# Attention and FFN block on 8 cores: transposed rows laid out tile by tile, stores of the FFN rows placed behind the weight sums, a fourth staging buffer

### What does this kernel compute?

```python
def reference(x, w_qkv, w_proj, w1, b1, w2, b2):       # x: (4, 2048, 2048) float32
    xn = layernorm(x)
    return x + attn(xn, w_qkv, w_proj) + ffn(xn, w1, b1, w2, b2)

def act_quant(x):                     # int8 grid, one scale for each row
    s = 127.0 / clip(max(abs(x), axis=-1), 1e-05)
    return clip(round(x * s), -128, 127) / s

def weight_quant(w):                  # ternary, one scale for the whole tensor
    s = 1.0 / clip(mean(abs(w)), 1e-05)
    return clip(round(w * s), -1, 1) / s

def attn(xn, w_qkv, w_proj):          # 16 heads of 128, causal
    q, k, v = split(act_quant(xn) @ weight_quant(w_qkv).T)
    out = softmax(mask(q @ k.T * 128 ** -0.5)) @ v
    return act_quant(out) @ weight_quant(w_proj).T

def ffn(xn, w1, b1, w2, b2):          # 2048 -> 8192 -> 2048
    h = gelu(act_quant(layernorm(xn)) @ weight_quant(w1).T + b1)
    return act_quant(layernorm(h)) @ weight_quant(w2).T + b2
```

### What was edited?

- `xqT`, which held 16 column blocks of all 2048 rows, now holds each row tile's 16 blocks side by side (tile `t` at `t * C`). Evictions write it contiguously, and the units of `q` and `k` read 4 runs of 128 at a stride of `C` or `2 * C`.
- The eight `xq1T` tiles have a buffer each (before: two in turn). Their stores to `xf_d`, which ran between the loads of the row ring, come behind sum 45, among the loads of row tiles 12 to 15. The buffers of two of them are those of ternary pieces 4 and 5, two others those of the first group's `q`, and the rest lie in space that others take later; `x_evac`, `tern_half` and ScalarE wait for the stores.
- The row ring has five buffers (before: six).
- Piece 3 is staged in a buffer of its own (`ss[0]`), behind sum 43; before, it waited for the reading of piece 1.
- The scale arithmetic (`qs`, `dqv`) comes behind the first ternary piece, TensorE no longer waits for it, and the first units' evictions, row statistics and pieces stand in another order on VectorE and ScalarE.

```diff
--- before.py
+++ after.py
@@ -123,7 +123,7 @@
 
 def stage(n):
 
-    return n % 3 if n < 3 or n >= SW else n % 2
+    return 3 if n == 3 else n % 3 if n < 3 or n >= SW else n % 2
 
 
 def stage_before(n):
@@ -257,13 +257,14 @@
     ws = [at(f"ws{i}", 2048, F32, 152 + 8 * i) for i in range(3)]
     ss = [at(f"ss{i}", 2048, F32, (176, 184, 168)[i]) for i in range(3)]
     os_ = [at(f"os{i}", NT * 256, BF16, 192 + 4 * i) for i in range(2)]
-    xring = [at(f"xring{i}", C, F32, (64, 72, 80, 88, 96, 192)[i]) for i in range(6)]
-    xlate = [at(f"xlate{i}", C, F32, (72, 96, 192, 184)[i]) for i in range(4)]
-    xs = [xring[n % 6] for n in range(12)] + xlate
+    wl = ws + [ss[0]]
+    xring = [at(f"xring{i}", C, F32, (64, 72, 88, 96, 192)[i]) for i in range(5)]
+    xlate = [at(f"xlate{i}", C, F32, (96, 192, 72, 184)[i]) for i in range(4)]
+    xs = [xring[n % 5] for n in range(12)] + xlate
     xqb = [at(f"xqb{i}", C, BF16, 104 + 4 * i) for i in range(2)]
     yf = [at(f"yf{i}", C, F32, (112, 128)[i]) for i in range(2)]
     xq1 = [at(f"xq1_{i}", C, BF16, 136 + 4 * i) for i in range(2)]
-    xq1T = [at(f"xq1T{i}", C, BF16, 144 + 4 * i) for i in range(2)]
+    xq1T = [at(f"xq1T{i}", C, BF16, (80, 84, 144, 148, 36, 44, 52, 60)[i]) for i in range(NT)]
     xf = [at(f"xf{t}", C, BF16, 4 * t) for t in range(NT)]
     wr = [at(f"wr{i}", CC * 512, F8, (128, 48)[i]) for i in range(2)]
     wi = [at(f"wi{i}", 2048, I32, 152 + 8 * i) for i in range(3)]
@@ -311,10 +312,10 @@
     ld_const = sig("ld_const")
     ld_x = ring("ld_x", 8)
     ld_sum = ring("ld_sum", 5)
-    ld_w = ring("ld_w", 3)
+    ld_w = ring("ld_w", 4)
     ld_sum2 = ring("ld_sum2", 3)
     ld_sum3 = ring("ld_sum3", 2)
-    st_xf = ring("st_xf", 2)
+    st_xf = ring("st_xf", 8)
     ld_xf = ring("ld_xf", 8)
     st_o = ring("st_o", 2)
     ld_b1 = ring("ld_b1", 2)
@@ -399,20 +400,22 @@
                 s.dma_start(out=dst[:, :], in_=wa[(n + 3) % NA, :, :]).then_inc(ld_sum.sem(n), 16)
 
             def load_piece(n):
-                m = stage_before(n)
-                s.wait_ge(v_tern.sem, v_tern.at(("read", m, 1) if m < NA or m in ROUND16 else (m, 1)))
-                if stage_before(n) == 2:
-                    s.wait_ge(a_sum.sem, a_sum.at(NA + NS1 - 1))
-                s.dma_start(out=ws[stage(n)][:, :], in_=piece_src(n)).then_inc(ld_w.sem(stage(n)), 16)
+                if n == 3:
+                    s.wait_ge(a_sum.sem, a_sum.at(43))
+                else:
+                    m = stage_before(n)
+                    s.wait_ge(v_tern.sem, v_tern.at(("read", m, 1) if m < NA or m in ROUND16 else (m, 1)))
+                    if m == 2:
+                        s.wait_ge(a_sum.sem, a_sum.at(NA + NS1 - 1))
+                s.dma_start(out=wl[stage(n)][:, :], in_=piece_src(n)).then_inc(ld_w.sem(stage(n)), 16)
 
             for n in range(3, NA):
                 load_piece(n)
             for n in range(NA, NA + 7):
                 load_piece(n)
             s.wait_ge(p_u.sem, p_u.at((7, 19)))
-            s.wait_ge(st_xf.sem(6), st_xf.full(6))
-            s.wait_ge(st_xf.sem(7), st_xf.full(7))
             for t in range(NT):
+                s.wait_ge(st_xf.sem(t), st_xf.full(t))
                 s.dma_start(out=xf[t][:, :], in_=xf_d[t, :, :]).then_inc(ld_xf.sem(t), 16)
             for n in range(NA + 7, NA + 88):
                 load_piece(n)
@@ -427,23 +430,24 @@
 
             def store_xf(i):
                 g.wait_ge(v_xT.sem, v_xT.at((i // 2, 2 + i % 2, 1)))
-                g.dma_start(out=xf_d[i, :, :], in_=xq1T[i % 2][:, :]).then_inc(st_xf.sem(i), 16)
-
-            for n in range(6):
+                g.dma_start(out=xf_d[i, :, :], in_=xq1T[i][:, :]).then_inc(st_xf.sem(i), 16)
+
+            for n in range(5):
                 load_x(n)
-            for n in range(6, 12):
-                g.wait_ge(v_xq.sem, v_xq.at(((n - 6) // 2, n % 2)))
+            for n in range(5, 12):
+                g.wait_ge(v_xq.sem, v_xq.at(divmod(n - 5, 2)))
                 load_x(n)
-                if n % 2 == 1:
-                    store_xf(n - 7)
-                    store_xf(n - 6)
-            store_xf(6)
-            store_xf(7)
             g.wait_ge(a_sum.sem, a_sum.at(45))
-            for n, last in ((12, (3, 1)), (13, (5, 0)), (14, (5, 1))):
-                g.wait_ge(v_xq.sem, v_xq.at(last))
-                load_x(n)
+            g.wait_ge(v_xq.sem, v_xq.at((4, 1)))
+            load_x(12)
+            load_x(13)
+            store_xf(0)
+            store_xf(1)
+            g.wait_ge(v_xq.sem, v_xq.at((5, 1)))
+            load_x(14)
             load_x(15)
+            for i in range(2, 8):
+                store_xf(i)
 
             def store_o(gr):
                 g.wait_ge(a_o.sem, a_o.at(16 * gr + 15))
@@ -452,7 +456,7 @@
 
             for n in range(NS1):
                 if n == 0:
-                    g.wait_ge(a_sum.sem, a_sum.at(43))
+                    g.wait_ge(v_tern.sem, v_tern.at(("read", 3, 1)))
                 elif n == 1:
                     g.wait_ge(v_xq.sem, v_xq.at((7, 1)))
                 elif n == 2:
@@ -593,6 +597,8 @@
                         v.wait_ge(p_w2.sem, p_w2.at(m - 8))
                 if h == 0 and n >= 3:
                     v.wait_ge(ld_w.sem(stage(n)), stage_full(n))
+                if h == 0 and n in (4, 5):
+                    v.wait_ge(st_xf.sem(n - 2), st_xf.full(n - 2))
                 if n < NA:
                     near = wqn[n % 6][:, lo:hi]
                 elif n in ROUND16:
@@ -601,7 +607,7 @@
                         v.wait_ge(v_tern.sem, v_tern.at((n - 1, h)))
                 else:
                     near = wi[stage(n)][:, lo:hi]
-                v.tensor_scalar(near, ws[stage(n)][:, lo:hi], wsc[:, 4 + col:5 + col], 1.0, ALU.mult,
+                v.tensor_scalar(near, wl[stage(n)][:, lo:hi], wsc[:, 4 + col:5 + col], 1.0, ALU.mult,
                                 ALU.min).then_inc(v_tern.sem, v_tern.up(("read", n, h)))
                 v.wait_ge(v_tern.sem, v_tern.n)
                 if n < NA:
@@ -658,12 +664,13 @@
                     v.tensor_tensor(ve[:, c + 4:c + 6], ve[:, c + 2:c + 4], mv[:, 4 * k + 1:4 * k + 4:2],
                                     ALU.mult).then_inc(v_small.sem, v_small.up(("xst", k)))
 
+            def x_max(n):
+                v.wait_ge(a_x.sem, a_x.at(("xc", n)))
+                v.tensor_reduce(aa[:, n:n + 1], xs[n][:, :], op=ALU.max, axis=AX,
+                                apply_absolute_value=True).then_inc(v_small.sem, v_small.up())
+
             def x_scale(k):
                 c = 2 * k
-                for j in range(2):
-                    v.wait_ge(a_x.sem, a_x.at(("xc", 2 * k + j)))
-                    v.tensor_reduce(aa[:, c + j:c + j + 1], xs[2 * k + j][:, :], op=ALU.max, axis=AX,
-                                    apply_absolute_value=True).then_inc(v_small.sem, v_small.up())
                 v.reciprocal(both(rc, k), both(sds, k)).then_inc(v_small.sem, v_small.up())
                 v.wait_ge(v_small.sem, v_small.n)
                 v.tensor_tensor(aa[:, c:c + 2], aa[:, c:c + 2], rc[:, c:c + 2],
@@ -704,12 +711,13 @@
 
             def x_evac(k):
                 for j in kinds(k):
-                    if j >= 2 and k >= 1:
-                        v.wait_ge(st_xf.sem(2 * k + j - 4), st_xf.full(2 * k + j - 4))
+                    if k >= 6:
+                        v.wait_ge(st_xf.sem(2 * k + j - 8), st_xf.full(2 * k + j - 8))
                     for hh in range(2):
                         v.wait_ge(p_xT.sem, p_xT.at((k, j, hh)))
-                        dst = (xq1T[j - 2][:, hh * 1024:(hh + 1) * 1024] if j >= 2 else
-                               bass.AP(xqT, hh * 8 * TALL + tiles(k)[j] * P, [[CC * TALL, P], [TALL, 8], [1, P]]))
+                        lo = tiles(k)[j % 2] * C + hh * 1024
+                        dst = (xq1T[2 * k + j - 2][:, hh * 1024:(hh + 1) * 1024] if j >= 2 else
+                               xqT[:, lo:lo + 1024])
                         v.tensor_copy(dst, xT[xbank(k, j, hh) % 5][:, :]).then_inc(
                             v_xT.sem, v_xT.up((k, j, hh)))
 
@@ -732,6 +740,8 @@
                 if k >= 2:
                     x_quant(k - 2)
                 if 1 <= k <= 6:
+                    x_max(2 * k - 2)
+                    x_max(2 * k - 1)
                     x_scale(k - 1)
                     bck_diag(k - 1)
                 if k < 6:
@@ -741,15 +751,6 @@
                     bck_evac(k - 2)
             wscale_sum(0, 0, NA)
             wscale_fin(0, scp[:, 0:1], 3.0 * C * C, 1.0e-5)
-            v.tensor_tensor(wsc[:, 16:17], wsc[:, 0:1], wsc[:, 0:1], ALU.mult).then_inc(v_small.sem, v_small.up())
-            v.wait_ge(v_small.sem, v_small.n)
-            v.tensor_scalar(qs[:, 0:8], amq[:, 0:8], wsc[:, 16:17], SCALE, ALU.mult,
-                            ALU.mult).then_inc(v_small.sem, v_small.up())
-            v.tensor_scalar(dqv[:, 0:16:2], amq[:, 0:8], wsc[:, 0:1], None,
```

(59 more changed lines are left out.)

### What did one profiled run look like?

The page is one execution under the profiler, slowest core; times in us unless marked ns, Lnnn a source line. Parts: engine busy times, 40 slices in busy tenths (PEclk is TensorE's granted clock), DMA queues, the critical chain, the costliest instruction groups (busy, mean ns, idle before and its releaser), DMA issues.

```text
span 2137.8 us, 36008 instructions; the slowest of 8 cores (2126.3 to 2137.8 us)
## 1 busy us (share of the span) xinstructions
PE 1879.8 (88%) x11992; PEld 1051.2 (49%) x11992; DVE 1368.4 (64%) x2238; ACT 1079.9 (51%) x1629; POOL 371.6 (17%) x528
## 2 busy tenths in 40 slices
PE   0320799999999999999889999999899999999997
PEld 0220365756666665757444444444355444444443
DVE  3881746555555555555768999878877496556551
ACT  4987236767666776766565666654288600000000
POOL 0100001011110101110002222222111155233240
PEclk9665899999999999999999999999999999999999
DMA  9999546776777776776537777775699687566531
GB/s 310 326 324 323 174 150 224 260 272 234 273 258 255 249 268 247 267 263 217 209 103 247 265 273 272 274 261 204 208 303 290 201 269 242 189 221 200 203 134 40
DMA packets 84981, 507.93 MB, mean 238 GB/s; under 512 B 11968, under 2 KB 12224, under 8 KB 33984
## 3 DMA queue, kind: packets, MB, share of 16 engines
q1 hardware_dynamic: 35712, 252.89, 34.8%
q0 software_dynamic: 44480, 235.96, 31.3%
q10 hardware_dynamic: 4608, 16.78, 2.8%
HBM read 463.63 MB, written 41.94 MB: 236 GB/s over the span
## 4 chain that ended last, share of the span: by engine, by line
PE 76%; DMA 9%; DVE 6%; issue 5%; ACT 4%; ACTq 0%; DVEq 0%; SPq 0%; POOL 0%; POOLq 0%
PE bk L1486 21%; PE bk L1379 17%; PE ac L1303 9%; PE ac L1289 8%; DMA ws<-wa 8%; PE bk L1462 5%; PE ac L1296 4%; PE tp L1344 3%; PE op L1357 3%; PE sp L1320 2%; PE ac L1379 2%; PE bt L1436 1%; DVE mx L771 1%; DMA ss<-w 1%; ACT ws L1033 1%
## 5 line engine op out<-in xcount | busy, mean ns | idle before, releaser
L1486 PE MATMUL bk<-w2q,hqT 128*128 128x512 fp8e4 x2048 | 450.4, 381 | 5.1 <-DVE ao L1016 5.1
L1379 PE MATMUL bk<-wr,xf 128*128 128x512 fp8e4 x1792 | 388.5, 379 | 0.0
L1486 PEld LDWEIGHTS bk<-w2q,hqT 128*128 128x128 bf16 x2048 | 200.8, 98 | 251.2 <-issue 16.4
L1033 ACT ACTIVATE ss<-ss 128x2048 f32<-128x2048 f32 x144 | 274.7, 1909 | 24.5 <-DMA ss<-wa 14.5
L1111 ACT ACTIVATE pr<-sp,nb,qs 128x2048 bf16<-128x2048 f32 (+7 forms) x128 | 167.9, 1312 | 224.6 <-DVE nb L774 224.5
L1379 PEld LDWEIGHTS bk<-wr,xf 128*128 128x128 bf16 x1792 | 175.1, 98 | 209.1 <-issue 0.2
L604 DVE TENSOR_SCALAR wi<-ws,wsc 128x1024 int32<-128x1024 f32 x176 | 166.9, 948 | 124.8 <-PE bk L1486 122.6
L1303 PE MATMUL ac<-wq,xqT 128*128 128x256 bf16 x2048 | 233.0, 274 | 4.8 <-ACT qT L1095 3.1
L1289 PE MATMUL ac<-xqT,wq 128*128 128x512 bf16 x1024 | 232.8, 382 | 4.5 <-DVE wq L608 4.4
L771 DVE TENSOR_REDUCE mx<-sp 128x1 f32<-128x2048 f32 (+7 forms) x128 | 173.6, 1356 | 72.2 <-PE sp L1321 71.5
L1303 PEld LDWEIGHTS ac<-wq,xqT 128*128 128x128 bf16 x2048 | 199.1, 98 | 29.0 <-issue 5.6
(11 more groups left out here) (156 smaller groups left out, 2367.8 us busy)
## 6 DMA issues: line engine op xcount, KB each, us to landing
ws<-w SPq DMA_DIRECT2D x128, 1024.0 KB, 6.3
ss<-w POOLq DMA_DIRECT2D x110, 1024.0 KB, 7.4
ws<-wa SPq DMA_DIRECT2D x75, 1024.0 KB, 8.7
ss<-wa SPq DMA_DIRECT2D x18, 1024.0 KB, 14.0
sz<-w POOLq DMA_DIRECT2D x18, 1024.0 KB, 7.7
ss<-wp POOLq DMA_DIRECT2D x16, 1024.0 KB, 7.3
h_d<-hr POOLq DMA_DIRECT2D x128, 128.0 KB, 5.3
ws<-wp SPq DMA_DIRECT2D x16, 1024.0 KB, 7.0
```

The lines of the kernel that those rows point to most:

```text
L1033: a.activation(buf[:, :], buf[:, :], AF.Abs, accum_out=cs[:, n:n + 1]).then_inc(a_sum.sem, a_sum.up(n))
L1379: m = te.matmul(acc[:, :], xf[t][:, cc * P:(cc + 1) * P], wr[f % 2][:, cc * 512:(cc + 1) * 512], start=(cc == 0), stop=(cc == CC - 1))
L1486: m = te.matmul(bk[t][:, :], hqT[q][t][:, (fc % 16) * P:(fc % 16 + 1) * P], w2q[n % 8][:, e * 512:(e + 1) * 512], start=(fc == 0), stop=(f ...
```

### How long did it take before?

| what | us |
|---|---|
| time, median of 3 runs | 2142.51 (2142.01 to 2145.15) |
| profiled execution, its own time: span of the slowest core (2) | 2137.8 |
| spans of the eight cores | 2126.3 to 2137.8 |
| TensorE busy | 1879.8 (88% of the span) |
| VectorE busy | 1368.4 (64%) |
| ScalarE busy | 1079.9 (51%) |
| GpSimd busy | 371.6 (17%) |

### Did it help?

Run time went down by 1.3%.

| kernel | us, median | ratio to the kernel before | 95% interval |
|---|---|---|---|
| before | 2142.26 | | |
| after | 2114.07 | 0.9871 | 0.9854 to 0.9889 |

The kernel is about 28 us faster.

What follows compares the result with a forecast made beforehand. Transfers were taken to limit the weight-sum stage in the first 310 us, the kernel otherwise waiting on TensorE. Gains of 9 us there and 11 us behind the sum made 20, taken as 19: 2123.5 us, range 2114 to 2136.

Steps and rivals of the forecast that it cites:

- the two places: The weight-sum stage, limited by transfers, 9 us gained; and the stretch behind the sum up to the first scores, 11 us.
- the deduction made for the smaller row ring: Weight-sum stage: five row buffers ask late for a pair's second row tile, taking a fifth or more of the stores' gain.
- the second term: Behind the sum: own staging and new order give 10.5 us, moved scale arithmetic about 1 us; put at 11 us.
- The stores' term: Weight-sum stage: eight 512 KB stores leave, 4.2 MB at 321 to 346 GB/s, 12 to 13 us, put at 9 us.
- the feared round: VectorE's round for a row pair: second tile requested about 10 us ahead of use, its load taking 14.8 us in the median.
- The term behind the sum: TensorE's waits of 5.47 and 3.12 us and a unit near 2 us slow mostly go, plus about 1 us arithmetic: 11 us.
- The claim that the late stores are harmless: Behind the sum: stores share transfers with row tiles and pieces five and six, wanted only some 30 us later.
- The layout costs nothing: TensorE's reads of the transposed rows: the new address pattern should cost it nothing.

### Why was the prediction right in direction and short in size?

The forecast was 2123.5 us (2114 to 2136), 19 us faster; the kernel took 2114.07, 28 us faster, inside that range by 0.07 us, which is luck. The direction and the two places held, and so did the mechanism of each gain. What did not hold is the deduction made for the smaller row ring, and the second term left out waits that stood in the trace.

**The main cause is in two halves.** First, 4.2 MB of stores left a stage that the transfers bound. With only the stores put back among the first row loads, the kernel took 2125.2 us and the sum of the weights ended at 211.8 us instead of 199.4: 12.4 us. Second, the own staging of the fourth weight piece and the new order of the first units' work on VectorE and ScalarE together made the stretch from that sum to the first scores 11.7 us shorter (with the stores early, 85.19 us with both undone and 73.45 with both). TensorE is busy for 9 tenths and more of nearly everything behind that, so the shift reaches the end: the first scores come 25.9 us earlier, the mean span of the cores is 24.9 us shorter.

**The stores' term.** The prediction took 12 to 13 us for the stores, which the experiment confirms (12.4), and then gave back a fifth or more of it, down to 9, for a ring of five row buffers instead of six. This step failed. With the stores early and the ring of five, the sum ended at 211.8 to 212.3 us in three kernels, against 211.0 in the kernel before: ring, layout and own buffers together cost 0.8 to 1.3 us, not 3 to 4. Two things were wrong in it. A stall of VectorE was counted as time of the stage: with the stores put back alone, VectorE waited 22.4 us for row loads in the mean of the cores, 10 us more than before the change, and the sum ended 0.8 us later, because the transfers stayed at a share of 0.96 and above meanwhile. And the latency was read under the load that the change takes away: a row load took 14.8 us in the median in the kernel before and 14.4 with the stores put back, but 11.3 in the kernel after, where VectorE waits for row loads hardly longer than before (13.0 against 12.4 us) and the load of the feared round cost 1.34 us. The late stores with a ring of six were not run, so what the ring costs in the kernel after is not known by itself. The row work was even done 9.8 us earlier (151.2 us instead of 161.0), and ScalarE, which now is full in every stretch from 52 to 124 us, is idle for less of the stage. In the kernel before the last of these stretches read (core 2; cores 3, 5 and 7 have 21.09 to 23.45 us of ScalarE there)

```profile
100.00:124.00 24.00, 8.01 (x68) 6.79 (x68) 22.88 (x40) 20.44 (x18) 2.30 (x4) 0.61 0.99 323
```

(busy us of PE, PEld, DVE, ACT and POOL behind the length), with 20.44 us of ScalarE, where the kernel after has 23.91. The Trainium skill (HBM Reference, Specifications (TRN2)) gives about 358 GB/s for a core when both cores of a pair draw on the memory; the 345 to 346 GB/s in the rows of the pure sum stage and the 338 GB/s of the stores lie 3 to 6% below that, which agrees with a stage near that limit. The stores are issued by GpSimd and the weight loads by SyncE, and yet they took each other's time: the sum ended 12.4 us earlier when GpSimd's stores left. The Trainium skill (DMA: Bandwidth & Descriptors, Issuing engines are not separate DMA queues) says that both run on the same 16 engines; the 12.4 us agree.

**The term behind the sum.** The prediction counted 5.47 us of waiting for the late fourth piece, near 2 us of low clock after it, 3.12 us of waiting for ScalarE, and about 1 us of arithmetic: 11 us. Measured were 14.4. What it left out stood in the same trace: waits of 1.41 and 0.57 us of TensorE between the two, for evictions that row work held up, and slow matmuls also behind the 3.12 us wait, 1.4 us; together 3.4 us. The two waits, and the eviction on ScalarE that ends the first of them, behind 3.88 us of centring a pair of row tiles:

```profile
243.98 0.57 ACT L1095 ACTIVATE qT<-ac 128x512 bf16<-128x512 f32 x1
...
244.80 3.61 PE L1289 MATMUL ac<-xqT,wq 128*128 128x512 bf16 x16 [1.41 <-DVE wq L608]
252.44 3.61 PE L1296 MATMUL ac<-xqT,wq 128*128 128x512 bf16 x16 [0.57 <-DVE kT L760]
```

(The row of the first wait names `wq`; the accumulator that the unit writes is the one that this eviction frees, at 244.55 us, and the same wait in the kernel with the old order and late stores is put down to it.) The granted clock of the kernel before by stretch (third figure from the end), around both waits:

```profile
core 2: us, PE busy (x) PEld busy (x) DVE busy (x) ACT busy (x) POOL busy (x), PEclk, DMA share, GB/s
229.00:234.40 5.40, 0.00 (x0) 0.01 (x1) 3.10 (x6) 0.60 (x1) 0.00 (x0) 0.73 0.69 275
234.40:237.50 3.10, 3.08 (x8) 1.18 (x9) 3.00 (x6) 0.00 (x0) 0.00 (x0) 0.50 0.84 317
...
262.00:267.00 5.00, 4.34 (x27) 3.31 (x28) 3.50 (x7) 1.13 (x3) 0.00 (x0) 0.66 0.00 0
```

and of the kernel after, over the same work:

```profile
219.00:247.00 28.00, 27.82 (x191) 18.47 (x190) 24.25 (x39) 16.20 (x17) 0.53 (x1) 1.00 0.86 266
```

Behind the first wait the granted clock is 0.50, the lower of the two levels (1.2 GHz), and 0.66 over the 5 us around the beginning of the unit behind the second, so part of that ran at the lower level too; without the waits the clock stays at 1.00. The three units of 32 matmuls behind the 3.12 us wait took 12.06 us, where they take 10.64 at full clock on core 4 of the same kernel. In the mean of the eight cores the unit behind the first wait took 5.2 us instead of 3.6, and the three behind the second 12.3 instead of 10.6. The Trainium skill (TensorE: Matmul & The Clock Gate, Part 1: The HAM clock gate) puts the array at half clock after idleness; the trace agrees in most cases, but on single cores waits of 3.27, 3.31 and 3.33 us were followed by full speed.

**The claim that the late stores are harmless** held, within 0.2 us (73.69 against 73.45 us from the sum to the first scores), and the reason given, that pieces five and six are wanted only some 30 us behind the sum, needs the new order. In the kernel after, the fifth piece is begun 26.7 us behind the sum and its buffer is free. With the old order and own staging VectorE wants that piece 19.2 us behind the sum, waits 5.52 us for the store whose buffer it takes, and the evictions of two units stand behind it: there, moving the stores late makes the stretch 5.9 us longer (79.8 to 85.7). With the old order and old staging it makes it 5.5 us longer (85.2 to 90.7) in another way: the fourth piece shares the transfers with the stores and keeps VectorE waiting for 9.0 us instead of 4.7 (means of the cores). So the parts are not additive: with late stores the new order is worth 12.0 us (85.7 against 73.7), with early stores 6.4 (79.8 against 73.4).

**The layout costs nothing**, as predicted: a matmul of the units that read the new address pattern has a median of 379 ns before and after, and an eviction of 1024 columns into the transposed rows 681 ns before and 678 after.

Left open: 2.1 us of the 2.9 by which the stretch behind the sum is shorter even with stores, order and staging undone. A load of 1 MB that no longer competes with the fourth piece is the likeliest reason, as that piece comes 2.4 us less late; the load was not put back by itself, and the layout and the own buffers were not tried alone either. That the time fell by 28 us where the first scores moved by 26 is within the interval of the ratio (24 to 31 us).

### What carries over to other kernels?

Bytes taken out of a stage whose transfers run at 1.00 come back as bytes over the stage's GB/s, nearly in full, even where an engine looks full beside them. Do not price a smaller ring by the stalls of an engine that is not the limit of the stage: 10 us more of VectorE's waiting cost the stage about 1 us here. And do not take its latency from a trace that still has the bytes you remove. Where a store holds a buffer that a later step on the critical engine's feeder takes, put the evictions that release TensorE ahead of that step: here this made late stores cost 0.2 us instead of 5.9. Price a wait of TensorE together with the slow matmuls that can follow it: 1.6 and 1.7 us in the mean of the cores here, behind waits of 4.7 and 3.1 us.

### What did the runs show of the hardware that was not expected?

A wait of TensorE can cost a third to more than half of its own length again. In kernels with the old order, a wait of 2.73 us was followed by a unit of 16 matmuls that took 5.30 us, one of 2.81 us by 5.20 us, and one of 7.00 us by 6.31 us, where the unit takes 3.6 us on the full clock. But the length of one wait does not decide it: on core 7 of the kernel before, units behind waits of 3.33 and 3.31 us took 3.61 us, the full speed, and with stores, order and staging undone a wait of 2.81 us on one core was followed by 5.20 us and one of 3.12 us on the same core by no loss at all. The eight late stores of 512 KB took 14.4 to 34.9 us from issue to landing (median 29.8) behind and beside row loads and pieces, where early ones took 9.8 to 14.2 (median 11.7).
